# A fused decoder layer: new orders of the tasks of the last iteration and of the ending on TensorE, ScalarE and VectorE

**Trace summary.** The page is one execution under the profiler, slowest core; times in us unless marked ns, Lnnn a source line. Parts: engine busy times, 40 slices in busy tenths (PEclk is TensorE's granted clock), DMA queues, the critical chain, the costliest instruction groups (busy, mean ns, idle before and its releaser), DMA issues.

```text
span 1009.4 us, 15848 instructions
## 1 busy us (share of the span) xinstructions
PE 961.7 (95%) x5238; PEld 577.6 (57%) x5238; DVE 766.3 (76%) x1610; ACT 587.5 (58%) x837; POOL 148.8 (15%) x177
## 2 busy tenths in 40 slices
PE   5879999999999999999999999999999999998998
PEld 4434444556556665566556655665566654565777
DVE  3566756897899769987898779876998689737874
ACT  2436767655467565756566655756575556764533
POOL 2000000013012200221021211220022102211320
PEclk9889999999999999999999999999999999999999
DMA  6487786743320215120441126021602043005001
GB/s 172 109 269 230 239 263 200 229 107 116 82 68 2 64 48 157 49 64 2 130 121 36 27 69 182 7 57 53 177 22 63 15 141 76 1 10 160 0 1 43
DMA packets 77930, 97.38 MB, mean 96 GB/s; under 512 B 10383, under 2 KB 60370, under 8 KB 76850
## 3 DMA queue, kind: packets, MB, share of 16 engines
q1 hardware_dynamic: 77874, 96.69, 33.7%
HBM read 41.41 MB, written 29.36 MB: 70 GB/s over the span
## 4 chain that ended last, share of the span: by engine, by line
PE 72%; DVE 13%; SPq 5%; ACT 3%; issue 3%; DMA 2%; POOL 0%; POOLq 0%; DVEq 0%; ACTq 0%
PE y_ps L984 23%; PE x_ps L984 17%; PE pv_ps L984 9%; PE sm_ps L984 8%; PE st_ps L984 8%; DVE mx L1628 4%; PE y_ps L1147 3%; SPq L832 2%; ACT probs L1421 2%; PE y_ps L1113 1%; DMA xa<-in_x 1%; DMA q_st<-nm 1%; SPq L908 1%; DVE stat L1648 1%; PE x_ps L1075 1%
## 5 line engine op out<-in xcount | busy, mean ns | idle before, releaser
L1628 DVE TENSOR_REDUCE mx<-sm_ps 128x2 f32<-128x1024 f32 x256 | 312.0, 1219 | 98.4 <-PE sm_ps L984 97.3
L1421 ACT ACTIVATE probs<-st_ps 128x1024 f32<-128x1024 f32 x256 | 262.2, 1024 | 188.5 <-PE st_ps L984 183.0
L984 PE MATMUL pv_ps<-probs,v_all 128*32 128x512 f32 x1024 | 132.4, 604 | 0.4 <-ACT o_t L1421 0.4
L984 PE MATMUL sm_ps<-k_st,q_st 50*128 50x512 f32 x512 | 122.8, 472 | 4.6 <-DVE mx L1628 2.1
L984 PE MATMUL st_ps<-q_st,k_st 52*128 52x512 f32 x512 | 120.2, 464 | 4.1 <-ACT probs L1421 2.3
L984 PE MATMUL x_ps<-b_cat,pt 128*128 128x256 f32 x448 | 110.2, 386 | 0.0
L984 PEld LDWEIGHTS sm_ps<-k_st,q_st 50*128 50x128 f32 x512 | 48.9, 185 | 88.4 <-issue 42.7
L984 PEld LDWEIGHTS x_ps<-b_cat,pt 128*128 128x128 f32 x448 | 80.9, 190 | 20.8 <-issue 9.9
L984 PEld LDWEIGHTS st_ps<-q_st,k_st 52*128 52x128 f32 x512 | 48.5, 184 | 67.5 <-issue 30.9
L699 POOL TENSOR_TENSOR px<-px,cst 128x512 f32<-128x512 f32 x56 | 57.9, 1045 | 197.0 <-DVE cst L1723 196.8
L984 PE MATMUL y_ps<-a_cat,xt_hi 128*128 128x512 f32 x232 | 77.8, 417 | 0.3 <-DVE xt_lo L1618 0.2
(11 more groups left out here) (304 smaller groups left out, 1693.2 us busy)
## 6 DMA issues: line engine op xcount, KB each, us to landing
a_scr<-a_cat SPq DMA_DIRECT2D x16, 1024.0 KB, 5.8
a_cat<-a_scr SPq DMA_DIRECT2D x8, 2048.0 KB, 8.8
q_st<-qk_hi SPq DMA_DIRECT2D x128, 64.0 KB, 2.2
k_st<-qk_hi SPq DMA_DIRECT2D x128, 64.0 KB, 2.2
b_scr<-b_cat SPq DMA_DIRECT2D x8, 1024.0 KB, 5.1
b_cat<-b_scr SPq DMA_DIRECT2D x16, 512.0 KB, 11.1
xa<-in_x SPq DMA_DIRECT2D x9, 512.0 KB, 4.3
q_st<-qk_lo SPq DMA_DIRECT2D x64, 64.0 KB, 2.2
```

The costliest lines, as they stand in the source:

```text
L984: return nc.tensor.matmul(dst, lhs, rhs, start=start, stop=stop, **kw)
L1421: return nc.scalar.activation(dst, src, f, **kw)
L1628: nc.vector.tensor_reduce(mx[:, c % 2, 0:16].rearrange("p (m x) -> p m x", m=2)[:, :, col], sm_ps[:], axis=AX, op=ALU.max).then_inc(sm_tak ...
```

**Old kernel.**

| | us |
|---|---|
| median of 3 runs | 1012.16 (1010.55 to 1015.98) |
| the profiled execution, its whole time | 1011.2 |
| its span, first to last instruction | 1009.4 |
| LAST, from TensorE's first to TAIL's first matmul | 821.1 to 919.6 |
| TAIL, to TensorE's last matmul | 919.6 to 1006.1 |
| busy: TensorE, VectorE, ScalarE, GpSimd | 961.7, 766.3, 587.5, 148.8 |

**Reference program.**

```python
x = x + self_attention(layernorm(x))      # 16 heads of 16, bias on q, k, v; entry (0, -1) and (-1, 0) masked
# cross-attention: 16 heads of 64, context of 64 tokens, bias on the output
xn = layernorm(x) * gamma + beta
x = x + (softmax(q(xn) k(ctx).T / 8) v(ctx) @ w_out + b_out) * tanh(gate)
# feed-forward with factored weights, gated by a sparse router over 16 experts
a = entmax15(layernorm(layernorm(x) @ proj))
z1 = (concat(xn, 1) @ Win1) * (a @ C1);  h = gelu(z1 @ Wout1.T)          # 257 -> 128 -> 1024
z2 = (concat(h, 1) @ Win2) * (a @ C2);   x = x + z2 @ Wout2.T            # 1025 -> 128 -> 256
```

**Change tried.** The six tables of LAST and TAIL are put into new orders. Each table holds the same tasks as before, none is added or dropped, and the programs of SyncE and GpSimd don't change. All stages ahead of LAST are the same. What changes with the order: which of the five banks a task of TAIL uses, and how often ScalarE's tables are loaded, which goes from 22 times to 25 in the program, since ET 0 now stands between H 7 and SC 4 and another ET at the very end. The number of places in LAST and TAIL where TensorE goes from one kind of task to another falls from 206 to 165. The tables are two lines shorter, so that each line after them has a number lower by two (L1618 is L1616).

```diff
@@ LAST_DVE, its first line
-    (7, "M", 0), (7, "EN", 1), (7, "TN", 0), (7, "Z2", 0), (7, "M", 1), (7, "EN", 2), (7, "EN", 3), (7, "M", 2),
+    (7, "EN", 1), (7, "EN", 2), (7, "M", 0), (7, "TN", 0), (7, "EN", 3), (7, "M", 1), (7, "Z2", 0), (7, "M", 2),
...
@@ LAST_ACT, its end
-    (7, "P", 60), (7, "H", 4), (7, "H", 5), (7, "X3", 0), (7, "X3", 1), (7, "H", 6), (7, "P", 62), (7, "H", 7),
-    (7, "SC", 4))
+    (7, "P", 58), (7, "P", 60), (7, "H", 4), (7, "H", 5), (7, "P", 62), (7, "H", 6), (7, "H", 7), (7, "ET", 0),
+    (7, "SC", 4))
...
@@ TAIL_PE, its first lines
-    (8, "OT", 0, 0), (7, "ZM", 6, 0), (8, "OT", 1, 0), (7, "Z1", 0, 0), (7, "ZM", 7, 0), (8, "OT", 2, 0),
-    (7, "Z1", 1, 0), (8, "ON", 0, 0), (8, "Y", 0, 0), (8, "ON", 1, 0), (8, "Y", 1, 0), (8, "OT", 3, 0),
+    (7, "Z1", 0, 0), (7, "ZM", 6, 0), (7, "ZM", 7, 0), (8, "OT", 0, 0), (8, "OT", 1, 0), (8, "AT", 0, 0),
+    (7, "Z1", 1, 0), (8, "OT", 2, 0), (8, "OT", 3, 0), (8, "ON", 0, 0), (8, "ON", 1, 0), (8, "Y", 0, 0),
...
@@ TAIL_DVE, its end
-    (8, "EN", 7), (9, "Y", 0), (9, "EN", 8), (9, "Y", 1), (9, "Z1G", 0), (9, "EN", 9), (9, "ZL", 0), (9, "EN", 10),
+    (8, "LN3A", 3), (8, "X3", 2), (8, "X3", 3), (9, "EN", 6), (8, "EN", 7), (9, "EN", 8), (9, "EN", 9), (9, "EN", 10),
+    (9, "Z1G", 0), (9, "Z2", 0), (9, "ZL", 0), (9, "EN", 11), (9, "EN", 12), (9, "Y", 0), (9, "Y", 1), (9, "EN", 13),
```

**Estimate beforehand.** TensorE was taken as the bound, idle only 10.0 us from 821.1 us on. Terms 0 + 4.2 - 3.1 + 0 + .4 gain 1.5: 1011.2 - 1.5 = 1009.7, with .96 added 1010.7 us; range 1005.5 to 1016.

**After the run.** Faster: a run takes 0.54% less time than it did.

The changed kernel takes 1008.36 us (median of 22 runs, 1005.01 to 1012.46), the kernel before 1013.86 (22 runs, 1010.3 to 1019.33). The ratio is 0.9946, with a 95% interval of 0.9933 to 0.996: .54% faster. The profiled execution took 1006.72, its span is 1004.9; that is 4.5 us less than the profiled execution of before.

A forecast was written before the change was run, and what follows sets the result against it.

The forecast's parts named there:

- LAST, 0: Last iteration: TensorE's idle 2.45 us can go or grow, the added table load is covered; taken as 0.
- Rival B: First 39.3 us: VectorE made idle where it nearly sets the pace, 3.6 us more, 1014.3 (1018 if idle triples); chance .20.
- The front of the ending, 4.2: From the ending's start to the first H: three TensorE gaps, 4.30 us in all, become .1; 4.2 gained.
- the .25 of the prediction: Front of the ending: ZL placed about .25 us ahead of GpSimd's copy; otherwise ZL costs 1.7 more, 1.0 of it covered.
- The second half of the layernorm, 3.1 lost: Ending, behind ZL: new waits of 1.0 us ahead of X2 0, .3 at X2 2, 1.8 at S 0.
- The bound of 5.0: Second half of the layernorm: loss of 5.0 us if GpSimd's 1.89 us copy also held up the LN2S beside it.
- The rest, .4: From 941 us on: gaps to 969 stay (.9), those from 969.4 on go from 2.33 to 1.9; .4 gained.
- The clock, 0: Half-clock stretch in the ending, costing 1.7 us: let fall again behind the new gaps; 0, bounds 0 to 1.7 gained.
- rival A: Ending: clock holds (1.7 us) and the bias add blocks less than 1.8; 1007.5, or 1005.9; chance .28.
- The fewer changes of kind: TensorE: fewer changes between kinds of task priced at 0, as gaps that count have an engine or DMA as releaser.
- Rival D: Start of the ending: table loads hold ScalarE twice as long, SC 4 late, OT 0 waits 3.1 us, 1013.8; chance .05.
- the margin of .8: Between LAST and the ending: TensorE's 7.8 us of work ahead of OT 0 covers SC 4, done 7.0 us later.

The follow-up runs named there:

- The ending alone: The kernel before with only the three new orders of the ending (TAIL): 1012.35 us, ratio .9987 (.9964 to 1.0009).
- after_bias_late: The changed kernel, only that GpSimd's bias add into res waits until all four subtractions of X2 are done: 1005.33 us, ratio .992 against the kernel before.
- after_zl_late: The changed kernel, only that VectorE's ZL waits for GpSimd's copy into xo: 1012.04 us, ratio .9979 against the kernel before.
- before_copy_late: The kernel before, only that GpSimd's copy into xo waits for ZL of the ending: 1012.11 us, ratio .9979 (.9961 to .9996).
- last_only: The kernel before with only the three new orders of the last iteration (LAST): 1012.61 us, ratio .9991 (.997 to 1.0011).
- after_copy_bias_late: The changed kernel, only that GpSimd's copy into xo and bias add both wait for all four X2 subtractions: 1005.62 us, ratio .9925 against the kernel before.

**Why the prediction was right in direction and too small.**

The forecast was 1.5 us of gain; the trace shows 4.8 from LAST to the last matmul. By the terms of the sum:

- LAST, 0: it is 98.5 and 98.4. The idle time there grew from 2.5 to 3.0, and TensorE's own rows took as much less. Rival B, a VectorE that slows the first 39 us, did not come.
- The front of the ending, 4.2: the three gaps of 4.30 are gone. ZL started 1.2 and ended .55 ahead of GpSimd's copy, a larger margin than the .25 of the prediction. What the prediction said only in passing, that TensorE's work up to AT is as long as entmax, holds because entmax starts 2.9 us earlier behind the start of the new LAST. The ending alone, where it doesn't hold, waits 2.67.
- The second half of the layernorm, 3.1 lost: 1.05 + .35 + 1.53 = 2.93. The wait of S 0 is by the cause named, as after_bias_late shows. The wait of X2 0 has another: not the length of VectorE's list but the copy, which held up var; with the copy late the wait is .18. That 1.05 came where 1.0 was forecast is luck: from the end of ZL (931.18) to X2 0 VectorE's way took 4.4 us and not 5.2, the .86 that var stood included, and TensorE's work 3.4 and not 4.2. The bound of 5.0 had the copy hold up LN2S; the first two were nearly done when it started, and it was var that stood.
- The rest, .4: TensorE's idle time in the ending behind S 0 was 3.23 and is 2.78.
- The clock, 0: this is the term that was mis-sized. The prediction let the clock fall again; no half clock followed the new gaps, and 1.7 us came back. The five kernels with a wait of 2.67 to 3.24 us in the ending each had half clock right behind it; right behind the waits of 1.55 and less in the others none came. That a long wait brings it is shown by after_zl_late, and by before_copy_late for its absence, each in one execution. That is what the rule of the Trainium skill cited in the prediction says ("TensorE: Matmul & The Clock Gate", "Why this matters for your kernels"), and rival A carried it with its 1.7. But it isn't the whole: half clock also came at 916.66 and 920.46 in two kernels with no such wait ahead, so that a single execution can mislead.
- A term that was missing: a wait costs more than its idle time. The first matmul behind a wait moves TensorE's end on by .20 to .27 us more than the same matmul does without one. Y 0 in the earlier trace rows ends 1.13 us behind its wait; in the changed kernel, where it waits for nothing, it ends .87 behind the end of the row ahead of it (925.77 and 926.64):

```profile
925.17 0.60 PE L1111 MATMUL st_ps<-ident,xn 128*128 128x128 f32 x4
925.61 1.03 PE L982 MATMUL pv_ps<-wout_t,zbuf 128*128 128x256 f32 x4
```

The ending had 12 such waits and has 6, counting every idle time of more than .05 us: 2.9 us in all before and 1.4 now. I had counted the idle time alone. This is read from the two traces and not tried by itself. The fewer changes of kind, which the prediction priced at 0, are worth little in the ending: a matmul of OT, T, Y or O behind one of another kind, without a wait, moves the end on by at most .02 more than behind its own, and 23 such changes are gone there.

The terms of the ending above it give 4.3 - 2.93 + .45 + 1.7 = 3.5 of the 4.65 by which the ending is shorter (86.46 and 81.81). The 1.1 left over are the missing term, which the count puts at 1.5; the .4 between them is not explained. So 2.8 of the 4.65 came by terms that the sum had at nothing, and the measured time lies in the range because the range was wide enough to hold rival A's clock as well. Rival D, a table load that costs more than its 1.28, falls: in the earlier trace rows and in all kernels here the next activation starts within .02 of the load's end where it waits for nothing else. That the load and its one-element activation cost 1.6 us of waiting where nothing covers them is shown by last_only; the margin of .8 that the prediction gave was .7.

The difference of the medians, 5.5 us, is larger than that of the profiled executions, 4.5. Part of it is the clock over the whole program: its mean is .9875 in the 73 runs of before taken beside the experiments and .9889 in the 22 of the changed kernel, and in either a run with .001 more takes about .7 us less. So about 1.0 of the 5.5 goes with the clock, an estimate; where in the program it was lost is known for the profiled executions alone.

**What to carry to other kernels.**

Orders of neighbouring stages hang together: measure each alone before crediting one, since here each was worth nothing that could be told and both together .54%. Where a long GpSimd operation on SBUF can slide, put it beside VectorE operations that it doesn't hold up (the last section has which these were): moving two of them gained another third of what the reordering of six tables had brought, by the trace (1.7 and 4.8 us). And price a wait of TensorE above its idle time: here its first matmul cost .20 to .27 us more, and a long wait brought half clock.

**What the runs showed of the hardware that was not expected.**

Some of VectorE's operations stand still beside a GpSimd operation, however small they are: var on 128x2 elements took 1.03, 1.31 and 1.90 us beside the copy, .17 without it, and a subtraction of two SBUF operands 2.13 beside the bias add, .42 without it. Others on SBUF go on, so that SBUF alone isn't what decides. Here are two LN2M aggregates beside the copy in the changed kernel, and a sum of SU beside the bias add in after_copy_bias_late:

```profile
932.35 0.24 DVE L1655 BATCH_NORM_AGGREGATE mv<-stat 128x2 f32<-128x6 f32 x2
```

```profile
941.09 0.68 DVE L1716 TENSOR_REDUCE cst<-probs 128x8 f32<-128x512 f32 x1
```

They take .24 and .68 without it too. Operations with an operand in PSUM keep their time as well: the WO add took .67 beside the copy, and C's subtraction .69 beside the bias add.

And half clock came in one window behind 3.41 of 3.41 us of busy TensorE (before_copy_late), while TensorE busy 2.48 and 2.17 of 3.41 us kept the full clock in the changed kernel; what else brings it was not found.
